# Sheaf phase of a graph network: three gather buffers instead of two, and a block's prefix scans moved into the next block's turn

## The chip, the core and the metric

The program runs on one core of a Trainium2 chip. The metric is the device time of one execution in microseconds. The engines are TensorE (PE), VectorE (DVE), ScalarE (ACT), GpSimd (POOL) and SyncE (SP); each works off its own instruction stream in order, and streams meet only at semaphores. DMAs are issued from the queues of SP, ACT and POOL.

## What is computed

A graph of 3125 nodes with 64 features and 100000 edges, sorted by destination, goes through four layers with a residual and a layer norm each. The change touches the third (the sheaf layer), whose edge part is, per edge from `row` (source) to `col` (destination), self loops included:

```python
Fve = _householder(_mlp(cat_ve, mlp1_w, mlp1_b, mlp2_w, mlp2_b))
Fue = _householder(_mlp(cat_ue, mlp1_w, mlp1_b, mlp2_w, mlp2_b))
xjr = xj.reshape(-1, D, H)
msg = jnp.einsum('eka,ekb,ebh->eah', Fve, Fue, xjr)
msg = msg * (dis[col] * dis[row])[:, None, None]
agg = jax.ops.segment_sum(msg.reshape(-1, D * H), col, num_segments=n)
```

`_mlp` is a two-layer network with a ReLU; `_householder` puts its six outputs into a unit lower triangular 4x4 matrix and takes the orthogonal factor of it.

## The kernel before

The kernel is a row of phases with a barrier of all engines between them. The sheaf phase (`sheaf_phase`) works in 25 blocks (`HB`) of 4096 edges: four quarters of the edge list with 1024 edges (`SBLK`) each, so that a block has 32 tiles (`TB`) of 128 edges. A block 0 before them does the self loops. For every block n:

- **SP** loads what belongs to destinations: `first_rows` (the table rows of edges that begin a run of one destination) and the masks `cont4` and `cont2` that say where a run goes on (`load`, 12 DMAs, lines 1494 to 1496). Buffers are double. `again` lets a load go only when the four scans of the block that used the masks are done (`scanned`), the destination scan too (`spread`), and PE has turned the rows (`rows_turned`).
- **POOL** gathers the 96 values of each edge's source node into `got_s[u]`: 32 indirect DMAs (line 1534), 128 rows each. It waits for the indices (`staged`) and for `messaged`, which DVE counts up when the messages of a block are done; with two buffers gather n can begin when the messages of block n-2 are done.
- **PE** turns `first_rows` into `pd` (line 1669); DVE spreads it along the edges with a scan (`along`, line 1570). PE then adds the destination part and the source part `zin` (ACT's copy from `got_s`, line 1735) in `pz`, ACT applies the ReLU (line 1731), PE computes the six entries of each matrix in `pp`, and ACT writes them out as `low` and `basis` (lines 1745 to 1749). This is `hidden_and_entries` on PE and `sources`, `hide`, `entries_out` on ACT.
- **DVE** computes the two orthogonal factors and the messages (`messages`): a first part up to line 1602, then `between`, in which the destination scan of block n+1 stands, then from line 1606 on a second part that needs the square roots from ACT (`roots`, line 1739). The second part ends with seven products and sums on 128x2048 elements, lines 1625 and 1630.
- **PE** turns the messages into `pin` in four pieces (`to_scan`, line 1707), **DVE** scans each piece (line 1655), **PE** turns the sums back into `pout` (line 1720), and **ACT** copies them out (line 1769) and stores them in `sums` (line 1773).

Within the body of block n, PE first does the rows and the entries of block n+1 and only then waits for the messages of n (`messaged`) and turns them; DVE scans the pieces of n at the end of the body of n; ACT does `sources`, `hide` and `entries_out` of n+1 and then copies the sums of n out. All this is written out by hand: the order of the code is the order on each engine. Steps between DVE's own instructions are kept by the semaphore `dv`.

Of the kernel before, what the change touches and what calls it, by code (L numbers as in the profile page):

```python
# [25 lines left out]
F = 64  # L26
# [1300 lines left out]
HB = QT // SB  # L1327
SBLK = SB * P
assert NC <= TB and HB % 2 == 1 and HB * SB == QT and 2 * H16 == M

# [85 lines left out]
def sheaf_phase(nc, io, dram, keep):  # L1416
# [6 lines left out]
    with phase(nc, "sh") as ph:  # L1423
        got_s = [ph.sb(f"got_s{u}", [P, TB, WS]) for u in range(2)]
        st_src = [ph.sb(f"st_src{u}", [P, SB, 4], I32) for u in range(2)]
        cont4 = [ph.sb(f"cont4{u}", [P, SBLK]) for u in range(2)]
        cont2 = [[ph.sb(f"cont2{g}_{u}", [P, SBLK]) for u in range(2)] for g in range(2)]
        first_rows = [ph.sb(f"first_rows{u}", [P, SB, 4, M]) for u in range(2)]
# [30 lines left out]
             "turned", "scanned", "backed", "copied", "stored", "rows_turned", "spread", "dv"))  # L1459
        got = [ph.sem(f"got{u}") for u in range(2)]  # L1460
        seq_in = [ph.sem(f"seq_in{u}") for u in range(2)]
# [7 lines left out]
        def loop(eng, body):  # L1469


            body(1, 1, 0)
            with eng.Fori(0, HB // 2 - 1) as it:
                body(it * 2 + 2, 0, it)
                body(it * 2 + 3, 1, it + 1)
            body(HB - 1, 0, HB // 2 - 1)
            body(HB, 1, HB // 2)

# [3 lines left out]
        @block.sync  # L1482
        def _(sp):
            for k in range(8):
                sp.dma_start(bias1[H16 * k:H16 * k + H16, :], column(io["L2_gnn_mlp1_b"])).then_inc(loaded, 16)
            sp.dma_start(bias2[:, :], row(io["mlp2_b"]).to_broadcast([P, 6])).then_inc(loaded, 16)
            sp.wait_ge(zero, 1)
            for k in range(8):
                sp.dma_start(w2[H16 * k:H16 * k + H16, 6 * k:6 * k + 6], io["mlp2_T"]).then_inc(loaded, 16)

            def load(b, at, u):
                for k in range(4):
                    of = dram["cont"][k:k + 1, ds(at, SBLK)]
                    sp.dma_start(first_rows[u][:, :, k, :], spread_d[k, b]).then_inc(rows_in[u], 16)
                    sp.dma_start(cont4[u][M * k:M * k + M, :], of.to_broadcast([M, SBLK])).then_inc(seq_in[u], 16)
                    sp.dma_start(cont2[k // 2][u][F * (k % 2):F * (k % 2) + F, :], of.to_broadcast([F, SBLK])).then_inc(seq_in[u], 16)

            load(0, 0, 1)
            load(1, SBLK, 0)
            at, done, masks = (sp.alloc_register(n) for n in ("sheaf_edges_at", "sheaf_blocks_done", "sheaf_masks_done"))  # L1500
            sp.reg_mov(at, SBLK)
            sp.reg_mov(done, 0)
            sp.reg_mov(masks, 0)

            def again(u):
                sp.reg_add(at, at, SBLK)
                sp.reg_add(done, done, 1)
                sp.reg_add(masks, masks, 4)
                n_done, n_masks = sp.snap(done), sp.snap(masks)
                sp.wait_ge(zero, 1)  # L1510
                sp.wait_ge(scanned, n_masks)
                sp.wait_ge(spread, n_done)
                sp.wait_ge(rows_turned, n_done)
                load(n_done + 1, sp.snap(at), u)

            with sp.Fori(0, (HB - 3) // 2):
                again(1)
                again(0)
            again(1)

        @block.gpsimd
        def _(pool):
            turn = pool.alloc_register("sheaf_turn")
            pool.reg_mov(turn, 0)

            def body(n, u, it):
                pool.reg_add(turn, turn, 1)
                now = pool.snap(turn)
                pool.wait_ge(ready, 1)
                pool.wait_ge(staged, now)  # L1530
                pool.wait_ge(messaged, now)
                for i in range(SB):
                    for k in range(4):
                        pool.indirect_dma_start(  # L1534
                            got_s[u][:, 4 * i + k, :], None, dram["sheaf_src"],
                            bass.IndirectOffsetOnAxis(st_src[u][:, i, k:k + 1].bitcast(U32), 0)).then_inc(got[u], 16)

            loop(pool, body)

        @block.vector  # L1540
        def _(dve):
# [17 lines left out]
            dve.wait_ge(ready, 2)  # L1559
            dve.sem_inc(messaged, 1)  # L1560

# [3 lines left out]

            def along(n, u, it):

                dve.wait_ge(seq_in[u], it * 128 + 128)
# [5 lines left out]
            def messages(n, u, s, between=lambda: None):  # L1574

# [47 lines left out]
                for k in range(4):  # L1623
                    b = ORDER[k]
                    s.do(dve.tensor_tensor(
                        t4 if k else m4,
                        got_s[u][:, :, 2 * H16 + H16 * b:2 * H16 + H16 * (b + 1)].rearrange("p t (o h) -> p t o h", o=1)
                        .to_broadcast([P, TB, 4, H16]), ga[:, :, :, k:k + 1].to_broadcast([P, TB, 4, H16]), ALU.mult))
# [9 lines left out]
            s.do(dve.tensor_copy(keep["loops"][:, :, :], msg[:, 0:NC, :]))  # L1638
            along(1, 1, 0)

            def body(n, u, it):
                dve.wait_ge(got[u], it * 512 + 512)
                if not is_block(n, HB - 1, HB):
                    stage(n + 1, u)
# [6 lines left out]
                messages(n, u, s, between)  # L1651
                assert s.n == PER
                for j, (k, h) in enumerate(PIECES):
                    dve.wait_ge(turned, n * 4 + j - 3)
                    dve.tensor_tensor_scan(run[k][h][:, :], cont2[k][u][:, 512 * h:512 * h + 512], pin[j % 2][:, :],  # L1655
                                           run[k][1 - h][:, 511:512], ALU.mult, ALU.add).then_inc(scanned, 1)
                    dve.wait_ge(scanned, n * 4 + j - 3)

            loop(dve, body)

        @block.tensor
        def _(pe):
            pe.wait_ge(loaded, 16 * 17)
            pe.wait_ge(ready, 2)

            def turn_rows(n, u, it):
                pe.wait_ge(rows_in[u], it * 64 + 64)
                for i in range(SB):
# [24 lines left out]
            hidden_and_entries(0, 0)  # L1693
            turn_rows(1, 1, 0)
            hidden_and_entries(1, 1)
            pe.sem_inc(copied, 1)

            def body(n, u, it):
                if not is_block(n, HB):
                    turn_rows(n + 1, 1 - u, it + (1 - u))  # L1700
                    hidden_and_entries(n + 1, 1 - u)
                pe.wait_ge(messaged, n + 2)

                def to_scan(j):
                    k, h = PIECES[j]
                    for i in range(4 * h, 4 * h + 4):
                        ins = pe.transpose(pin[j % 2][:, P * (i % 4):P * (i % 4) + P],  # L1707
                                           msg[:, 4 * i + 2 * k:4 * i + 2 * k + 2, :].rearrange("p t f -> p (t f)"),
                                           keep["ident"][:, :])
                    ins.then_inc(turned, 1)  # L1710

                to_scan(0)
                to_scan(1)
                for j, (k, h) in enumerate(PIECES):
# [6 lines left out]
                    ins.then_inc(backed, 1)  # L1721

            loop(pe, body)

        @block.scalar
        def _(act):
# [5 lines left out]

            def sources(n, u, it):
                act.wait_ge(got[u], it * 512 + 512)
                act.activation(zin[:, :, :], got_s[u][:, :, 0:M], ACT.Copy).then_inc(zined, 1)  # L1735

# [17 lines left out]
            roots(0)  # L1754
            sources(1, 1, 0)
            hide(1)
            entries_out(1)

            def body(n, u, it):
                roots(n)  # L1760
                if not is_block(n, HB):
                    sources(n + 1, 1 - u, it + (1 - u))
                    hide(n + 1)
                    entries_out(n + 1)
                if not is_block(n, 1):
# [6 lines left out]
                for k in range(4):  # L1772
                    act.dma_start(sums_d[k, n - 1], out_t[:, :, k, :]).then_inc(stored, 16)

            loop(act, body)
            act.wait_ge(stored, HB * 64)

# [318 lines left out]
```

## Time and profile before

| | us |
|---|---|
| median of three runs | 4936.68 (the fastest 4922.68) |
| profiled execution, its own time | 4946.43 |
| its span, first to last instruction | 4944.7 |
| sheaf phase in it | 3089.00 to 4538.29 |

Times in the rows below are microseconds from the span's start. The profile gives the busy time of each engine, its instructions in order of time, and for each idle stretch of an engine what ended it. A row such as `[19.83 <-DVEq L1631]` says that the engine stood idle for 19.83 us before the instruction, until DVE's sequencer had counted up a semaphore at line 1631. Rows with "x4" join neighbouring instructions of one line. The time that a POOL row shows is that of issuing an indirect DMA, not that of its transfer.

### The profile page before, as it was taken

How to read it: one execution, taken by the hardware profiler on the slowest of the kernel's cores; microseconds unless marked ns; L12 is line 12 of the kernel's file. 1: busy time of each engine (PE TensorE's matmuls, PEld its weight loads, DVE VectorE, ACT ScalarE, POOL GpSimd, SP SyncE). 2: the span in 40 equal slices, each digit the busy share in tenths (PEclk: the TensorE clock that was granted, in tenths of full speed). 3: DMA queues.
4: the chain of work that ended last, by engine and by line, in shares of the span. 5: the costliest groups of instructions: out<-in, count | busy, mean ns of one | idle time of the engine just before them, and what ended most of it. 6: DMA issues, size and time to landing. Idle time of an engine off the chain costs nothing. (4 is left out here: it accounts for less than half of the span.)

```text
span 4944.7 us, 54333 instructions
## 1 busy us (share of the span) xinstructions
PE 2709.2 (55%) x16582; PEld 1871.7 (38%) x16582; DVE 3214.9 (65%) x4727; ACT 1274.2 (26%) x1892; POOL 1995.8 (40%) x1835
## 2 busy tenths in 40 slices
PE   1056565556534777797996993233343333331476
PEld 1044344434312445465564661222222222221355
DVE  9476666766433788565564653676777676675796
ACT  0011111111102677253452550011111001110484
POOL 4577777777740121000000002766566666662000
PEclk9966666666656899898998995565555555555698
DMA  5166566655512886342341420344334433341242
GB/s 172 36 149 157 150 151 151 153 147 147 125 25 96 313 327 256 117 157 88 135 155 67 157 103 17 63 89 97 78 78 95 90 79 79 80 95 40 92 168 72
DMA packets 738055, 598.79 MB, mean 121 GB/s; under 512 B 486055, under 2 KB 676612, under 8 KB 714476
## 3 DMA queue, kind: packets, MB, share of 16 engines
q1 hardware_dynamic: 462650, 389.91, 26.8%
q0 software_dynamic: 64032, 141.68, 10.1%
q10 hardware_dynamic: 211282, 66.03, 5.7%
q8 instruction: 53, 0.87, 0.1%
q14 instruction: 38, 0.31, 0.0%
HBM read 396.80 MB, written 200.61 MB: 121 GB/s over the span
## 5 line engine op out<-in xcount | busy, mean ns | idle before, releaser
L1534 POOL DMA_INDIRECT sh_got_s<-sheaf_src,sh_st_src x800 | 893.0, 1116 | 482.6 <-issue 239.9
L486 POOL DMA_INDIRECT ms_got_s<-table_src,ms_st_src x800 | 848.9, 1061 | 336.2 <-issue 328.8
L1047 DVE CUSTOM_DVE_ANT_0 c_xs<-c_pa,c_logs 128x1024 f32<-128x1024 f32 (+1 forms) x400 | 379.0, 968 | 190.8 <-PE c_pa L1154 113.0
L126 POOL DMA_INDIRECT spread<-dst_tab,first_idx x25 | 24.3, 971 | 1130.1 <-DVEq L100 1122.8
L991 PE MATMUL c_pa<-c_esT,c_v 128*64 128x128 f32 (+1 forms) x5000 | 399.8, 286 | 85.7 <-DVE c_esT L1061 59.1
L973 PE MATMUL c_pa<-ident,c_xs 128*128 128x128 f32 x2500 | 369.5, 286 | 0.0
L1154 PE MATMUL c_pa<-c_kT,c_q_st 64*128 64x512 f32 (+1 forms) x800 | 341.3, 547 | 43.4 <-DVE c_peaks L1047 27.9
L991 PEld LDWEIGHTS c_pa<-c_esT,c_v 128*64 128x64 f32 (+1 forms) x5000 | 277.9, 138 | 224.1 <-issue 119.5
L1017 ACT ACTIVATE c_xs<-c_xs,c_neg 128x1536 f32<-128x1536 f32 x200 | 317.9, 1589 | 56.4 <-DVE c_neg L1056 56.0
L1157 PE MATMUL c_pa<-c_kT,c_q_st 64*128 64x512 f32 x600 | 323.7, 649 | 0.0
L614 PE MATMUL ms_pc<-ms_hot_l,ms_hot_x 128*125 128x256 bf16 (+1 forms) x1408 | 240.0, 342 | 150.4 <-DVE ms_hot_l L518 150.4
L614 PEld LDWEIGHTS ms_pc<-ms_hot_l,ms_hot_x 128*125 128x125 bf16 x1408 | 211.4, 207 | 285.5 <-issue 264.6
L535 DVE TENSOR_TENSOR ms_sums<-ms_pc,ms_sums 125x256 f32<-125x256 f32 x704 | 297.4, 422 | 27.7 <-DVE ms_run_max L559 9.6
L973 PEld LDWEIGHTS c_pa<-ident,c_xs 128*128 128x128 f32 x2500 | 276.0, 143 | 70.9 <-issue 70.7
L1011 ACT ACTIVATE c_esT<-c_pa 128x512 f32<-128x512 f32 (+1 forms) x400 | 203.7, 513 | 370.7 <-PE c_pa L973 370.1
L1061 DVE COPY c_esT<-c_pa 128x512 f32<-128x512 f32 x300 | 206.7, 689 | 135.9 <-PE c_pa L973 135.6
L1682 PE MATMUL sh_pz<-ident,sh_zin 128*128 128x128 f32 x416 | 89.0, 400 | 358.4 <-ACT sh_zin L1735 303.5
L1655 DVE TENSOR_TENSOR_SCAN sh_run<-sh_cont,sh_run,sh_pin 128x512 f32<-128x512 f32 x100 | 128.0, 1280 | 199.2 <-PE sh_pin L1707 193.2
L1682 PEld LDWEIGHTS sh_pz<-ident,sh_zin 128*128 128x128 f32 x416 | 82.8, 304 | 394.8 <-ACT sh_zin L1735 339.1
L1669 PE MATMUL sh_pd<-ident,sh_first_rows 128*128 128x128 f32 x200 | 49.1, 427 | 299.5 <-DMA sh_first_rows<-spread 299.5
L557 DVE TENSOR_TENSOR_SCAN ms_run_sum<-ms_cont,ms_run_sum,ms_h 128x512 f32<-128x512 f32 x50 | 64.2, 1284 | 227.2 <-ACT ms_h L676 227.2
L670 ACT ACTIVATE ms_gate<-ms_cont 128x512 f32<-128x512 f32 x50 | 31.5, 630 | 689.8 <-issue 282.9
(369 smaller groups left out, 5851.2 us busy)
## 6 DMA issues: line engine op xcount, KB each, us to landing
c_logs<-logs SPq DMA_DIRECT2D x75, 1562.5 KB, 6.4
prefix<-ms_sums SPq DMA_DIRECT2D x44, 1792.0 KB
logs<-c_logs SPq DMA_DIRECT2D x25, 1562.5 KB, 7.0
at_logs<-logs SPq DMA_DIRECT2D x25, 1562.5 KB
runs<-ms_out_t ACTq DMA_DIRECT2D x200, 128.0 KB
sh_cont<-cont SPq DMA_DIRECT2D x100, 256.0 KB, 6.4
sums<-sh_out_t ACTq DMA_DIRECT2D x100, 256.0 KB
ms_seq<-in_dst_seq SPq DMA_DIRECT2D x200, 64.1 KB
```

Of the source, the lines that this page charges most:

```text
L486: pool.indirect_dma_start(got_s[u][:, i, q, :], None, dram["table_src"], bass.IndirectOffsetOnAxis(st_src[u][:, i, q:q + 1].bitcast(U32), ...
L535: dve.tensor_tensor(sums[u][:, at:at + 2, :], pc[j % 4][0:ND5 * HI, 2 * g:2 * g + 2, :], base.to_broadcast([ND5 * HI, 2, LOW]), ALU.add).t ...
L614: ins = pe.matmul(pc[j % 4][0:ND5 * HI, i:end, :], hot_x[k % 2][:, 4 * h + i, 0:ND5 * HI], hot_l[k % 2][:, 4 * h + i, :].rearrange("p (o n ...
L973: ins = pe.transpose(self.pa[0:m, 4 + g % 3, P * j:P * j + P], self.xs[i % self.ring][:, P * k:P * k + m], ident)
L991: ins = pe.matmul(self.pa[lo:lo + F, 7, 0:P], self.v[0:m, k, :], self.esT[0:m, k, :], start=(k < 2), stop=(k >= NC - 2), tile_position=(0, ...
L1011: act.activation(to, of, ACT.Copy).then_inc(self.even, 1)
L1017: act.activation(part, part, ACT.Exp, bias=self.neg[i % self.unroll][:, 0:1], accum_out=self.parts[:, ds(c * 2 + h, 1)]).then_inc(self.exp ...
L1047: dve.tensor_tensor_reduce(xs[:, lo:lo + m], scores(b, lo, m), logs[:, lo:lo + m], 1.0, -3e38, ALU.add, ALU.max, self.peaks[:, b:b + 1]).t ...
L1061: dve.tensor_copy(to, of).then_inc(self.odd, 1)
L1154: ins = pe.matmul(pa[:, 2 * (b % 2), 0:min(m, SW)], q[0:F, :], kT[0:F, lo:lo + min(m, SW)], start=True, stop=True, tile_position=(0, 0))
L1157: ins = pe.matmul(pa[:, 2 * (b % 2) + 1, 0:m - SW], q[F:P, :], kT[F:P, lo + SW:lo + m], start=True, stop=True, tile_position=(F, 0))
L1534: pool.indirect_dma_start(got_s[u][:, 4 * i + k, :], None, dram["sheaf_src"], bass.IndirectOffsetOnAxis(st_src[u][:, i, k:k + 1].bitcast(U ...
```

## The change

`got_s` gets three buffers (`RING`), and so does the mask `cont2`, which the scans now need for longer; the other buffers stay double. `messaged` begins at 2 instead of 1, so that gather n waits for the messages of block n-3. DVE does the four scans of block n-1 in the middle of the body of block n (in `between`, behind the destination scan); a last call does those of block 25. PE's steps that feed the scans and turn the sums back (`sums_back`) and ACT's copies and stores (`sums_out`) are put in the body of n accordingly, ahead of the entries of block n+1. SP's load of block m waits for the scans of block m-3 and for the destination scan and the turned rows of block m-2. The loops are unrolled six blocks deep (`TURN`), since two and three buffers alternate. The instructions of a block and their shapes are the same.

```diff
+RING = 3
+TURN = 2 * RING
...
-        got_s = [ph.sb(f"got_s{u}", [P, TB, WS]) for u in range(2)]
+        got_s = [ph.sb(f"got_s{r}", [P, TB, WS]) for r in range(RING)]
...
             load(0, 0, 1)
-            load(1, SBLK, 0)
+            load(1, SBLK, 2)
+            sp.wait_ge(spread, 1)
+            sp.wait_ge(rows_turned, 1)
+            load(2, 2 * SBLK, 3)
...
+            def following(c):
...
+                sp.wait_ge(scanned, n_pieces)
                 sp.wait_ge(spread, n_done)
                 sp.wait_ge(rows_turned, n_done)
-                load(n_done + 1, sp.snap(at), u)
+                load(n_done + 1, sp.snap(at), c)
...
-            dve.sem_inc(messaged, 1)
+            dve.sem_inc(messaged, RING - 1)
...
+            def scans(c, it):
+                n, r = number(c, it), c % RING
+                for j, (k, h) in enumerate(PIECES):
+                    dve.wait_ge(turned, n * 4 + j - 3)
+                    dve.tensor_tensor_scan(run[k][h][:, :], cont2[k][r][:, 512 * h:512 * h + 512], pin[j % 2][:, :],
+                                           run[k][1 - h][:, 511:512], ALU.mult, ALU.add).then_inc(scanned, 1)
+                    dve.wait_ge(scanned, n * 4 + j - 3)
...
                 def between():
                     if not is_block(n, HB):
-                        along(n + 1, 1 - u, it + (1 - u))
+                        along(c + 1, it)
+                    if not is_block(n, 1):
+                        scans(c - 1, it)
...
+            def body(c, it):
+                n = number(c, it)
+                if not is_block(n, HB):
+                    turn_rows(c + 1, it)
+                if not is_block(n, 1):
+                    sums_back(number(c - 1, it))
+                if not is_block(n, HB):
+                    hidden_and_entries(number(c + 1, it), (c + 1) % 2)
+                pe.wait_ge(messaged, n + RING)
+                to_scan(0)
+                to_scan(1)
...
+            def body(c, it):
+                n = number(c, it)
+                roots(n)
+                if not is_block(n, 1):
+                    sums_out(number(c - 1, it))
+                if not is_block(n, HB):
+                    sources(c + 1, it)
+                    hide(number(c + 1, it))
+                    entries_out(number(c + 1, it))
```

On DVE, the kernel before has this in the middle of block 2 (`sh_of_dst` is the destination scan, `sh_q` the start of the second part; REGISTER_ALU and ISA rows are the bookkeeping of waits):

```order
L1602 RECIPROCAL sh_inverse<-sh_dots 128x128
L73 REGISTER_ALU
L1568 ISA
L1570 SCALAR_TENSOR_TENSOR sh_of_dst<-sh_cont,sh_of_dst,sh_pd 128x1024
L1606 TENSOR_TENSOR sh_q<-sh_basis,sh_rn 128x128x4
```

and the changed kernel this, in the same place (`sh_run` are the scans of pieces):

```order
L1622 RECIPROCAL sh_inverse<-sh_dots 128x128
L73 REGISTER_ALU
L1590 SCALAR_TENSOR_TENSOR sh_of_dst<-sh_cont,sh_of_dst,sh_pd 128x1024
L1664 ISA
L1665 SCALAR_TENSOR_TENSOR sh_run_0<-sh_cont_2,sh_run_1,sh_pin 128x512
L1664 REGISTER_ALU
L1665 SCALAR_TENSOR_TENSOR sh_run_1<-sh_cont_2,sh_run_0,sh_pin 128x512
L1664 REGISTER_ALU
L1665 SCALAR_TENSOR_TENSOR sh_run_0<-sh_cont_2,sh_run_1,sh_pin 128x512
L1665 SCALAR_TENSOR_TENSOR sh_run_1<-sh_cont_2,sh_run_0,sh_pin 128x512
L1626 TENSOR_TENSOR sh_q<-sh_basis,sh_rn 128x128x4
```

The four scans have come between the first and the second part; they are those of the block before. On PE, the body of block 2 before (`sh_pd` the rows, `sh_pz` and `sh_pp` the entries of block 3, `sh_pin` and `sh_pout` the messages and sums of block 2):

```order
L1669 MATMUL sh_pd<-ident,sh_first_rows 128x128 x8
L1676 ISA
L1678 MATMUL sh_pz<-sh_of_dst,ident 128x512 x2
L1682 MATMUL sh_pz<-ident,sh_zin 128x128 x8
L1685 REGISTER_ALU
L1687 REGISTER_ALU
L1688 MATMUL sh_pp<-sh_brow,sh_ones 128x384
L1690 MATMUL sh_pp<-sh_w,sh_hz 128x48 x8
L1707 MATMUL sh_pin<-ident,sh_msg 128x128 x8
L1715 ISA
L1707 MATMUL sh_pin<-ident,sh_msg 128x128 x4
L1720 MATMUL sh_pout<-ident,sh_run_0 128x128 x4
```

and in the changed kernel the part of it between the rows and the entries of block 3:

```order
L1697 MATMUL sh_pd<-ident,sh_first_rows 128x128 x8
L1736 ISA
L1729 MATMUL sh_pin<-ident,sh_msg 128x128 x4
L1741 MATMUL sh_pout<-ident,sh_run_0 128x128 x4
L1736 REGISTER_ALU
L1729 MATMUL sh_pin<-ident,sh_msg 128x128 x4
L1741 MATMUL sh_pout<-ident,sh_run_1 128x128 x4
L1736 REGISTER_ALU
L1741 MATMUL sh_pout<-ident,sh_run_0 128x128 x4
L1741 MATMUL sh_pout<-ident,sh_run_1 128x128 x4
L1704 REGISTER_ALU
L1706 MATMUL sh_pz<-sh_of_dst,ident 128x512 x2
```

The pieces and sums, now those of block 1, stand ahead of the entries of block 3; behind the entries come, as the last rows of the body, the first eight transposes into `sh_pin` for block 2.

## Rows read from the trace of the kernel before

**Rows 1.** Windows, sheaf phase: us; PE, PEld, DVE, ACT, POOL busy; clock; DMA.
```profile
3089.00:4538.30 1449.30, 505.90 (x1984) 370.87 (x1984) 1013.09 (x946) 156.29 (x307) 893.02 (x800) 0.57 0.39 82
```
**Rows 2.** Waits in the sheaf phase: us in total, times, longest.
```profile
ACT sh_zin L1735 <- DMA sh_got_s<-sheaf_src,sh_st_src: 602.5, 25, 35.5
...
POOL sh_got_s L1534 <- DVEq L1631: 226.0, 12, 23.3
...
DVE sh_run L1655 <- PE sh_pin L1707: 193.2, 41, 17.1
DVE sh_of_dst L1570 <- PE sh_pd L1669: 143.5, 20, 8.4
```
**Rows 3.** Groups by line, POOL and DVE: busy, mean ns, idle before.
```profile
L1534 POOL DMA_INDIRECT sh_got_s<-sheaf_src,sh_st_src x800 | 893.0, 1116 | 482.6 <-issue 239.9
...
L1570 DVE TENSOR_TENSOR_SCAN sh_of_dst<-sh_cont,sh_of_dst,sh_pd 128x1024 f32<-128x1024 f32 x25 | 58.7, 2347 | 164.5 <-PE sh_pd L1669 143.5 <-DMA sh_cont<-cont 20.7 <-DVE sh_inverse L1602 0.2
```
**Rows 4.** Timeline of POOL: first issues of gathers 1, 2, 3, 6, 7, 10, 11, 12.
```profile
3101.58 1.01 POOL L1534 DMA_INDIRECT sh_got_s<-sheaf_src,sh_st_src  x1 [16.76 <-DVE sh_st_src L1563]
...
3151.97 0.94 POOL L1534 DMA_INDIRECT sh_got_s<-sheaf_src,sh_st_src  x1 [0.30 <-issue]
...
3201.56 0.94 POOL L1534 DMA_INDIRECT sh_got_s<-sheaf_src,sh_st_src  x1 [0.30 <-issue]
...
3373.40 0.94 POOL L1534 DMA_INDIRECT sh_got_s<-sheaf_src,sh_st_src  x1 [19.83 <-DVEq L1631]
...
3422.44 0.94 POOL L1534 DMA_INDIRECT sh_got_s<-sheaf_src,sh_st_src  x1 [0.30 <-issue]
...
3592.05 0.94 POOL L1534 DMA_INDIRECT sh_got_s<-sheaf_src,sh_st_src  x1 [18.58 <-DVEq L1631]
...
3627.55 2.02 POOL L1534 DMA_INDIRECT sh_got_s<-sheaf_src,sh_st_src  x1 [0.30 <-issue]
...
3629.87 2.02 POOL L1534 DMA_INDIRECT sh_got_s<-sheaf_src,sh_st_src  x1 [0.30 <-issue]
...
3641.51 0.94 POOL L1534 DMA_INDIRECT sh_got_s<-sheaf_src,sh_st_src  x1 [0.30 <-issue]
...
3702.30 0.94 POOL L1534 DMA_INDIRECT sh_got_s<-sheaf_src,sh_st_src  x1 [19.83 <-DVEq L1631]
```
**Rows 5.** Timeline of DVE: scans of pieces of block 8, two products of block 9.
```profile
3592.48 5.40 DVE L1655 TENSOR_TENSOR_SCAN sh_run<-sh_cont,sh_run,sh_pin 128x512 f32<-128x512 f32 x4 [1.27 <-PE sh_pin L1707]
...
3626.46 2.29 DVE L1625 TENSOR_TENSOR sh_term<-sh_got_s,sh_g 128x2048 f32<-128x2048 f32 x1
3628.78 2.29 DVE L1630 TENSOR_TENSOR sh_msg<-sh_msg,sh_term 128x2048 f32<-128x2048 f32 x1
```
**Rows 6.** Instructions on the tile `got_s`: shortest, median and longest in ns.
```profile
L1625 DVE TENSOR_TENSOR sh_term<-sh_got_s,sh_g x78: 2291/2293/2294, 3129.0 to 4516.6; 128x2048 f32<-128x2048 f32 x78
```
**Rows 7.** Timeline of ACT: from gather 10 landed to the last write of `basis`.
```profile
3642.81 1.06 ACT L1735 ACTIVATE sh_zin<-sh_got_s 128x1024 f32<-128x1024 f32 x1 [34.45 <-DMA sh_got_s<-sheaf_src,sh_st_src]
...
3655.09 0.31 ACT L1749 ACTIVATE sh_basis<-sh_pp 128x64 f32<-128x64 f32 x1
```
**Rows 8.** Timeline of SP and PE: a load's first issue, its rows turned.
```profile
3598.12 0.40 SPq L1494 DMA_DIRECT2D sh_first_rows<-spread  x1
...
3613.37 1.97 PE L1669 MATMUL sh_pd<-ident,sh_first_rows 128*128 128x128 f32 x8 [13.51 <-DMA sh_first_rows<-spread]
```
**Rows 9.** Timeline of the phase's end: last issue, block 25, next phase.
```profile
4459.47 0.94 POOL L1534 DMA_INDIRECT sh_got_s<-sheaf_src,sh_st_src  x1 [0.30 <-issue]
...
4488.68 0.33 DVE L1585 TENSOR_TENSOR sh_cross<-sh_low 128x128 f32<-128x128 f32 x1
...
4498.72 0.69 DVE L1606 TENSOR_TENSOR sh_q<-sh_basis,sh_rn 128x512 f32<-128x512 f32 x1 [0.54 <-ACT sh_rn L1739]
...
4521.38 1.97 PE L1707 MATMUL sh_pin<-ident,sh_msg 128*128 128x128 f32 x8 [30.55 <-DVEq L1631]
...
4538.29 1.32 SPq L1795 DMA_DIRECT2D sn_edge_rows<-sums  x3
```

More of the change, by code:

```diff
@@ L1328 @@
 SBLK = SB * P
+RING = 3
+TURN = 2 * RING
+assert HB % TURN == 1 and HB > TURN
 assert NC <= TB and HB % 2 == 1 and HB * SB == QT and 2 * H16 == M
@@ L1459, in sheaf_phase @@
              "turned", "scanned", "backed", "copied", "stored", "rows_turned", "spread", "dv"))
-        got = [ph.sem(f"got{u}") for u in range(2)]
+        got = [ph.sem(f"got{r}") for r in range(RING)]
         seq_in = [ph.sem(f"seq_in{u}") for u in range(2)]
@@ L1469, in loop, with number, side, ring @@
         def loop(eng, body):
[L1472 to L1477, printed above, removed]
+            body(1, 0)
+            with eng.Fori(0, HB // TURN - 1) as it:
+                for c in range(2, TURN + 2):
+                    body(c, it)
+            for c in range(2, TURN + 2):
+                body(c, HB // TURN - 1)
+        def number(c, it):
+            return it * TURN + c
+        def side(c, it):
+            return c % 2, it * (TURN // 2) + (c - 1) // 2
+        def ring(c, it):
+            return c % RING, it * (TURN // RING) + (c - 1) // RING
         def is_block(n, *blocks):
@@ L1524, in _ @@
             pool.reg_mov(turn, 0)
-            def body(n, u, it):
+            def body(c, it):
+                u, r = c % 2, c % RING
                 pool.reg_add(turn, turn, 1)
@@ L1572, in along, with messages @@
                 dve.wait_ge(spread, n)
-            def messages(n, u, s, between=lambda: None):
+            def messages(n, r, s, between=lambda: None):
                 dve.wait_ge(filled, n * 5 + 5)
@@ L1638, in _ @@
             s.do(dve.tensor_copy(keep["loops"][:, :, :], msg[:, 0:NC, :]))
-            along(1, 1, 0)
-            def body(n, u, it):
-                dve.wait_ge(got[u], it * 512 + 512)
+            along(1, 0)
+            def scans(c, it):
[6 more added lines that the diff above has]
+            def body(c, it):
+                n, (r, turns) = number(c, it), ring(c, it)
+                dve.wait_ge(got[r], turns * 512 + 512)
                 if not is_block(n, HB - 1, HB):
-                    stage(n + 1, u)
+                    stage(n + 1, c % 2)
                 def between():
                     if not is_block(n, HB):
-                        along(n + 1, 1 - u, it + (1 - u))
+                        along(c + 1, it)
+                    if not is_block(n, 1):
+                        scans(c - 1, it)
                 s = Steps(dve, dv, n * PER + 1)
-                messages(n, u, s, between)
+                messages(n, r, s, between)
                 assert s.n == PER
[L1653 to L1657, printed above, removed]
             loop(dve, body)
+            scans(TURN + 1, HB // TURN - 1)
         @block.tensor
@@ L1693, in _, with to_scan, sums_back @@
             hidden_and_entries(0, 0)
-            turn_rows(1, 1, 0)
+            turn_rows(1, 0)
             hidden_and_entries(1, 1)
             pe.sem_inc(copied, 1)
[L1698 to L1713, printed above, removed]
+            def to_scan(j):
+                k, h = PIECES[j]
+                for i in range(4 * h, 4 * h + 4):
+                    ins = pe.transpose(pin[j % 2][:, P * (i % 4):P * (i % 4) + P],
+                                       msg[:, 4 * i + 2 * k:4 * i + 2 * k + 2, :].rearrange("p t f -> p (t f)"),
+                                       keep["ident"][:, :])
+                ins.then_inc(turned, 1)
+            def sums_back(n):
                 for j, (k, h) in enumerate(PIECES):
@@ L1731, in hide, with sources @@
                 act.activation(hz[:, :, :], pz[:, :, :], ACT.Relu, bias=bias1[:, 0:1]).then_inc(hidden, 1)
-            def sources(n, u, it):
-                act.wait_ge(got[u], it * 512 + 512)
-                act.activation(zin[:, :, :], got_s[u][:, :, 0:M], ACT.Copy).then_inc(zined, 1)
+            def sources(c, it):
+                r, turns = ring(c, it)
+                act.wait_ge(got[r], turns * 512 + 512)
+                act.activation(zin[:, :, :], got_s[r][:, :, 0:M], ACT.Copy).then_inc(zined, 1)
             def roots(n):
@@ L1754, in _, with sums_out @@
             roots(0)
-            sources(1, 1, 0)
+            sources(1, 0)
             hide(1)
             entries_out(1)
[L1759 to L1764, printed above, removed]
+            def sums_out(n):
                 if not is_block(n, 1):
```

50 lines of the change are left out of this document (28 added, 22 removed).

## The prediction

> **What bounds the kernel now.** I read the windows by stage first. The sheaf phase lasts 1449.3 us (3089.00 to 4538.29) and nothing else in the program is touched; in it no engine is busy throughout: DVE 1013 us, POOL 893, PE 506, ACT 156 [rows 1]. A phase of 25 like blocks in which the two busiest engines have 70% and 62% is bound by something that passes between them, so the waits came next [rows 2]. ACT waits 602.5 us for gathered rows: the gather is what everything stands behind. POOL, which issues it, waits 226.0 us in only 12 waits, 18.8 us each, for DVE's line 1631, the count `messaged` that frees a gather buffer. DVE waits 193.2 us for its piece of `pin` and 143.5 us for `pd` [rows 2, 3].
>
> The timeline of POOL shows the rhythm [rows 4]. Gather 10 begins at 3592.05 and gather 11 at 3641.51 right behind it, without a wait; gather 11 ends at 3682.47 (3702.30 less the 19.83 of waiting); then POOL stands still until DVE frees a buffer. So with two buffers two gathers run back to back and then both buffers are held: one wait to each pair of blocks, 110.25 us a pair.
>
> The two gathers of a pair do not take equally long: 49.46 us and 40.96, for the same 32 issues. An issue is 0.94 us and 0.30 to the next, 1.245 together, 39.8 for 32; that is gather 11. Gather 10 lies beside DVE's seven products (lines 1625, 1630, 2.29 us each), and there one issue takes 2.02 us and the next comes 2.32 us later [rows 4, 5]: one issue to a product, where 1.245 would do. That costs 7 x 1.08 = 7.6 us, and the shorter products of the block the rest. The sums agree: (893.0 + 239.9) / 25 = 45.3 us a gather [rows 3], the mean of 49.5 and 41.0 (45.25). Gather 11 escapes because POOL is waiting while DVE multiplies.
>
> **The change part by part.**
> *Third gather buffer.* It removes POOL's 12 waits: the gather of block n waits for the messages of n-3 and for `st_src`, which DVE fills at the start of the body of block n-2. Both lie more than 30 us back at POOL's pace below. What is late next is POOL itself. It then issues without a stop, so every gather, and not every second one, lies beside one whole block of DVE's products. I therefore take the longer price for all: 49.5 us a gather, the start-to-start distance of gathers 10 and 11. Bounds: 49.04 (gathers 6 to 7) and 50.39 (1 to 2, at the phase's start) [rows 4]. The same 32 issues, waits and registers remain, so nothing else is added on POOL.
>
> *Does DVE keep up?* A block with no wait is 32.7 us (first instruction at 4488.68, last product done as PE takes it up at 4521.38) [rows 9], four scans of pieces 5.7 (5.40 plus gaps) [rows 5], the scan of destinations 2.35 [rows 3]: 40.8, of which 1013 us over 26 blocks, 39.0, is busy [rows 1]. Under 49.5, so DVE waits 8.7 us a block for the gather, and what it does inside that is free. Moving four scans between `sized` and `rooted` costs nothing beside this: the same instructions, and they now cover ACT's root too.
>
> *DVE's waits for `pin`.* PE's transposes of messages stand behind the entries of the next block, which wait for its gather; in every second block DVE waited for them, 17.1 us at the longest [rows 2]. Now these scans come in the middle of the next block, some 12 us behind the landing that both need. The 193.2 us go, but into the wait for the gather, not out of the time.
>
> *Row loads, SP.* A load is issued at 3598.12 and its rows are turned from 3613.37 on, 15.3 us later, for which PE and DVE wait [rows 8]. The load of block n+2 now waits for the scans of n-1, in the middle of the body of n, and is wanted in the middle of n+1: 49.5 less the 8.1 of both scans = 41 us of lead. The 143.5 us go in the same way. SP's order of 12 issues a load stays; it is queued behind the three waits that it had.
>
> *PE and ACT.* PE puts the sums of n-1 in front of the entries of n+1, ACT the four copies and the four stores in front of `sources(n+1)`. By DVE's clock in a block (start 0) the scans end at about 10.0 (4488.68 to 4498.72) + 2.4 + 5.7 = 18 [rows 3, 5, 9], copies and stores a few us later, and the next gather lands 49.5 - 12.6 = 37 after the start: a cover of over 10 us. From the landing on, the chain is zin, entries, `basis` written: 3642.81 to 3655.40, 12.6 us [rows 7], unchanged.
>
> *Start and tail.* Gathers 1 and 2 start alike in both; gather 3 begins at 3201.56 [rows 4]. 23 gathers at 49.5 from there end at 3201.56 + 1138.5 - 0.3 = 4339.8 instead of 4460.41 (4459.47 and 0.94). Behind the last issue come landing 1.6 (gather 10: from 3641.51 less 0.30 to 3642.81), chain 12.6, a block of 32.7, the scans of block 24, now inside it, 5.7, and from 4521.38 to the next phase 16.9 [rows 4, 7, 9]: 69.5, against 77.9 before (4460.41 to 4538.29), because DVE is no longer late there. The phase ends at 4409.3, 129.0 us earlier.
>
> **A rule weighed.** The row is that issues beside two-input products on DVE come 2.32 us apart, and that these products last 2291 to 2294 ns, all 78 of the `term` products, and start 2.32 apart beside POOL's issues [rows 4 to 6]. The Trainium skill ("SBUF — State Buffer", "Who interferes with whom") says that a tensor_tensor was not seen to stall descriptor generation, though two SBUF inputs contend with a GpSimd instruction that reads SBUF; by the first half a gather would stay at 41 us and the sum would be the first rival below. The same section calls the shared port a lock in which whoever is first blocks the other; by that DVE would also be held by POOL, the second rival. The trace shows POOL held and DVE not.
>
> **The sum.** The profiled execution took 4946.43 us; less 129.0 is 4817.4. It lies 9.75 above the median of the runs shown, 4936.68; I take off half of that: 4812. What a measurement tells from no change is about 2%, here 4838, so a saving under 99 us would not show.
>
> **The rivals.**
> 1. *Products do not hold POOL when it runs freely.* Then a gather is 41.3 us with its gap, DVE's 40.8 just under it; the phase ends at 3201.56 + 23 x 41.3 - 0.3 + 69.5 = 4220.7, 318 earlier: 4624. For it only gather 11's 41 us, and that had no product beside it; against it the 2.32 us beside gather 10 [rows 4], which comes from the products, not from the wait before. 0.04.
> 2. *Slower: POOL holds DVE.* Each of some 25 two-input instructions in a DVE block could wait for an issue in flight, 0.94 us at most: 40.8 + 23.5 = 64.3 a block, 23 x 64.3 in place of 23 x 49.5 gives 340 more than the sum: 5152. It decides from 55.1 us a block, where 3201.56 + 23P - 0.3 + 69.5 is 4538.29, so from 0.6 us an instruction. For it: POOL is now beside every DVE block. Against: the products beside gather 10 show no longer time and no longer gap [rows 5, 6]. 0.05.
> 3. *The new order puts the landing chain on DVE's path*: ACT's sources stand behind copies and stores that need DVE's scans. If that left the 12.6 us uncovered, a block would be 40.8 + 12.6 = 53.4, the phase 23 x 3.9 = 90 longer than in the sum: 4902, within 2%. Against: the 10 us of cover worked out above, and that PE and ACT do not wait for the messages of n before the entries of n+1. 0.11.
>
> **How the numbers follow.** The forecast has 0.80. Its own range: 49.04 to 50.39 a gather is -11 to +20 us, a tail like before +8, the fastest run shown 14 under the median: 4787 to 4840. For 8 in 10 I widen it to 4770, for products that hold POOL somewhat less, and to 4870, towards the third rival; left out are 0.04 + 0.05 and most of 0.11. Faster by over 2%: 0.80 less 0.03 for the end above 4838, plus 0.04 = 0.81; within 2%: 0.03 + 0.11 = 0.14; slower 0.05.
>
> **What would show it.** In the changed profile: POOL's waits for `messaged` gone, gathers 49 to 50 us apart from start to start, issues at 2.32 us beside the products in every block; DVE's waits for `pin` and `pd` near nothing, and in their place a wait of some 9 us a block at its first instruction, for `basis`; the phase some 1320 us long. Gathers at 41 us or products over 2.3 us would say that the first or second rival holds; POOL waiting for DVE again, that DVE's block is longer than 49.5, and then the forecast is wrong.

## The result, and the profile after

The changed kernel took 4807.22 us, the median of four runs (4797.32 to 4808.93). Against the kernel before on the same chip that is a ratio of 0.9747, with a 95% interval of 0.9715 to 0.978: 2.5% faster. The forecast was 4812. Two of the four executions of the kernel before there were disturbed (5045.63 and 5893.92 us); the comparisons, here and below, leave such runs out.

The first view is the windows of the changed kernel, the sheaf phase and what follows it (us, busy time and instructions of each engine, granted clock, DMA share, GB/s):

```profile
core 0: us, PE busy (x) PEld busy (x) DVE busy (x) ACT busy (x) POOL busy (x), PEclk, DMA share, GB/s
3089.00:4399.91 1310.91, 488.20 (x1984) 379.60 (x1984) 1015.53 (x946) 156.35 (x307) 984.52 (x800) 0.58 0.44 90
4399.91:4806.10 406.19, 238.98 (x2089) 176.17 (x2089) 301.72 (x505) 210.71 (x259) 23.58 (x25) 0.81 0.29 103
```

The phase begins at the same microsecond and takes 1310.91 us where it took 1449.30 [rows 1]: 138.4 less, and the whole span is 138.6 less (4944.7 to 4806.1). All of the gain lies in this phase. DVE does the same work in it (1013 and 1016 us); POOL, with the same 800 issues, is busy 91.5 us longer.

The waits in the phase, then the groups of the gather and the scans, after:

```profile
ACT sh_zin L1770 <- DMA sh_got_s<-sheaf_src,sh_st_src: 435.5, 25, 36.5
...
POOL sh_got_s L1554 <- issue: 243.5, 799, 0.3
...
DVE sh_cross L1605 <- ACT sh_basis L1784: 212.6, 26, 12.2
...
POOL sh_got_s L1554 <- DVE sh_st_src L1583: 16.7, 1, 16.7
```

```profile
L1554 POOL DMA_INDIRECT sh_got_s<-sheaf_src,sh_st_src x800 | 984.5, 1231 | 260.2 <-issue 243.5 <-DVE sh_st_src L1583 16.7
...
L1665 DVE TENSOR_TENSOR_SCAN sh_run<-sh_cont,sh_run,sh_pin 128x512 f32<-128x512 f32 x100 | 127.9, 1279 | 15.8 <-PE sh_pin L1729 8.0 <-DVE sh_inverse L1622 0.2
...
L1590 DVE TENSOR_TENSOR_SCAN sh_of_dst<-sh_cont,sh_of_dst,sh_pd 128x1024 f32<-128x1024 f32 x25 | 58.6, 2346 | 6.5 <-DVE sh_inverse L1622 6.5
```

POOL's twelve waits for messages (226.0 us, [rows 2]) are gone; one wait of 16.7 us is left, for the first indices. DVE's waits for `pin` and `pd`, 193.2 and 143.5 us, are 8.0 and nothing. In their place stands one wait a block at DVE's first instruction: 212.6 us for `basis`, in 26 waits.

The timeline of POOL after: gather 3 begins at 3201.71, 11 at 3591.20, 12 at 3641.95, and the last row is the last issue of gather 25. Below it, DVE beside gather 11:

```profile
3201.71 2.02 POOL L1554 DMA_INDIRECT sh_got_s<-sheaf_src,sh_st_src  x1 [0.30 <-issue]
...
3591.20 2.02 POOL L1554 DMA_INDIRECT sh_got_s<-sheaf_src,sh_st_src  x1 [0.30 <-issue]
...
3632.64 2.02 POOL L1554 DMA_INDIRECT sh_got_s<-sheaf_src,sh_st_src  x1 [0.30 <-issue]
3634.97 2.02 POOL L1554 DMA_INDIRECT sh_got_s<-sheaf_src,sh_st_src  x1 [0.30 <-issue]
...
3641.95 2.02 POOL L1554 DMA_INDIRECT sh_got_s<-sheaf_src,sh_st_src  x1 [0.30 <-issue]
...
4328.27 2.02 POOL L1554 DMA_INDIRECT sh_got_s<-sheaf_src,sh_st_src  x1 [0.30 <-issue]
```

```profile
3631.55 2.29 DVE L1645 TENSOR_TENSOR sh_term<-sh_got_s,sh_g 128x2048 f32<-128x2048 f32 x1
3633.88 2.29 DVE L1650 TENSOR_TENSOR sh_msg<-sh_msg,sh_term 128x2048 f32<-128x2048 f32 x1
...
3655.76 0.33 DVE L1605 TENSOR_TENSOR sh_cross<-sh_low 128x128 f32<-128x128 f32 x1 [9.81 <-ACT sh_basis L1784]
```

One issue to a product, 2.32 us apart, in every block. Such an issue, which ends 0.82 us after the DVE instruction beside it (3634.66 after 3633.84), is called held below. Gathers 3 to 25 begin 49.03 us apart in the mean (single ones 46.0 to 52.5). Of the 704 issue spacings of gathers 3 to 24, 157 are over 2.2 us, 7.1 to a gather: the seven products and sums of a block.

### The profile page after: what moved, and what is told of

It reads as the page before. It is cut to its first block and busy times, and to the rows that moved or that the text cites. A ratio compares the mean times of both kernels' runs of the same rounds, so it can differ in the third digit from the quotient of the medians.

```text
span 4806.1 us, 54034 instructions
## 1 busy us (share of the span) xinstructions
PE 2685.9 (56%) x16582; PEld 1878.5 (39%) x16582; DVE 3217.3 (67%) x4727; ACT 1274.5 (27%) x1892; POOL 2079.9 (43%) x1835
## 5 line engine op out<-in xcount | busy, mean ns | idle before, releaser
L1554 POOL DMA_INDIRECT sh_got_s<-sheaf_src,sh_st_src x800 | 984.5, 1231 | 260.2 <-issue 243.5
L1729 PE MATMUL sh_pin<-ident,sh_msg 128*128 128x128 f32 x400 | 101.9, 423 | 298.7 <-DVE sh_run L1665 278.5
L1154 PEld LDWEIGHTS c_pa<-c_kT,c_q_st 64*128 64x128 f32 x800 | 138.0, 193 | 183.0 <-issue 132.5
```

What stands on the lines that cost most here:

```text
L1154: ins = pe.matmul(pa[:, 2 * (b % 2), 0:min(m, SW)], q[0:F, :], kT[0:F, lo:lo + min(m, SW)], start=True, stop=True, tile_position=(0, 0))
L1554: pool.indirect_dma_start(got_s[r][:, 4 * i + k, :], None, dram["sheaf_src"], bass.IndirectOffsetOnAxis(st_src[u][:, i, k:k + 1].bitcast(U ...
```

## The experiments

Each was run in three rounds against the kernel before on the same chip (medians of it: 4935.41 us for the first four, 4938.46 for the next three, 4935.74 for the last two). Edits are against the changed kernel.

**The third buffer alone.** `got_s` and `cont2` keep three buffers; scans, copies out and loads go back to their old places, so the scans of n stand at the end of the body of n.

```diff
-                    if not is_block(n, 1):
-                        scans(c - 1, it)
...
+                scans(c, it)
...
-                if not is_block(n, 1):
-                    sums_back(number(c - 1, it))
...
+                sums_back(n)
```

> Three gather buffers, but scans, TensorE's and ScalarE's order, the masks and SP's load rule as before. Theory (the phase goes at POOL's pace once POOL never waits): POOL has no wait on the messages, gathers are 49 to 50 us apart; DVE keeps its wait for pd of some 7 us a block, but 40.8 + 7.5 = 48.3 still fits under 49, so nearly the whole gain is there: 4805 to 4835 us. Rival (the gain comes from DVE's waits for pin and pd that the moved scans take away): no more than a quarter of the gain, 4900 to 4940.

Measured: 4815.19 us, ratio 0.9743 (0.9716 to 0.9769), which can't be told from the whole change. Its waits in the phase:

```profile
POOL sh_got_s L1551 <- issue: 243.6, 799, 0.3
...
DVE sh_of_dst L1587 <- PE sh_pd L1692: 152.5, 20, 9.9
...
DVE sh_run L1662 <- PE sh_pin L1724: 48.7, 39, 15.0
...
DVE sh_cross L1602 <- ACT sh_basis L1777: 21.7, 2, 11.3
```

POOL waits no more for messages and gathers are 48.79 us apart. DVE still waits for `pd` and `pin`, and these waits cost nothing: they take the place of the wait for `basis`, which is 21.7 us and not 212.6. What the moved scans add shows at the end alone: from the last issue (ends 4328.52) to the next phase (4408.18) 79.7 us pass here, 69.6 in the changed kernel. The phase ends 8.3 us later for it, less than the intervals can part.

**The moved scans alone.** The order of the changed kernel with two gather buffers.

```diff
-        got_s = [ph.sb(f"got_s{r}", [P, TB, WS]) for r in range(RING)]
+        got_s = [ph.sb(f"got_s{r}", [P, TB, WS]) for r in range(2)]
...
-            dve.sem_inc(messaged, RING - 1)
+            dve.sem_inc(messaged, 1)
...
-                pe.wait_ge(messaged, n + RING)
+                pe.wait_ge(messaged, n + 2)
```

> The scans, TensorE's, ScalarE's and SP's order of the changed kernel, with two gather buffers. Theory: POOL waits for the messages again, but shorter, since a block's messages are now done 14.2 + 40.8 = 55 us after its gather's last issue; two gathers take 55 + 46 = 101 us, 50.5 a block, 23 x 1.5 = 35 above the changed kernel: 4830 to 4860. Rival (the third buffer is what counts): as before, 4910 to 4940. Rival (only the scans count): as the changed kernel, 4800 to 4812.

Measured: 4848.39 us, ratio 0.982 (0.9793 to 0.9846): 1.8% where the whole change gives 2.5%. Its waits:

```profile
DVE sh_cross L1605 <- ACT sh_basis L1784: 228.5, 25, 17.4
...
POOL sh_got_s L1554 <- DVE sh_st_src L1583: 117.5, 13, 16.7
```

Gathers are 51.39 us apart, where the kernel before needed 110.25 a pair (55.1). The second row names the copy of indices that DVE makes right behind the last sum, but that copy is for the next gather; by the code what POOL waits for is `messaged`, the count that frees the buffer. (16.7 us of it are the first indices, as in the other kernels.) With the scans out of its end, a block has its messages done sooner and the buffer comes free sooner; POOL's wait for a free buffer is about half as long (100.8 us for 226.0). The two parts of the change attack the same wait, so their gains don't add up.

**A longer DVE block, and a longer hold.** Two edits that lengthen DVE's block by the same 4.6 us. The first does the reduction that writes `g` three times (one input in SBUF), the second the product for k = 1 three times (two inputs in SBUF); both compute the same.

```diff
+                s.do(dve.tensor_reduce(g[:, :, :], gprod[:, :, :, :].rearrange("p t a (b k) -> p t (a b) k", k=4), AX.X, ALU.add))
+                s.do(dve.tensor_reduce(g[:, :, :], gprod[:, :, :, :].rearrange("p t a (b k) -> p t (a b) k", k=4), AX.X, ALU.add))
```

> The changed kernel with the reduction that makes g done three times in each block: 2 x 2.32 = 4.6 us more of DVE, by instructions with one SBUF input. Theory: DVE has some 8 us to spare a block and POOL is not held by a reduction, so only the tail grows: 4807 to 4816 us, gathers 49 us apart. Rival (DVE sets the pace): 25 x 4.6 = 116 more, 4923.

```diff
-                for k in range(4):
+                for k, adds in ((0, 0), (1, 0), (1, 0), (1, 1), (2, 1), (3, 1)):
...
-                    if k:
+                    if adds:
```

> The changed kernel with the product for k = 1 done three times in each block: 2 x 2.32 = 4.6 us more of DVE, by instructions with two SBUF inputs. Theory (each such product lets through one issue where 1.245 us would do): 2 x 1.08 = 2.2 us more a gather, 24 x 2.2 + 4.6 in the tail = 57 more, 4855 to 4870, gathers 51.2 us apart. Rival (DVE sets the pace): 116 more, 4923. Rival (what holds POOL is not the inputs of the product): as with the reduction, 4807 to 4816.

Measured: 4791.91 us, ratio 0.9704 (0.9677 to 0.9731), with the reductions; 4859.61, ratio 0.9834 (0.9808 to 0.986), with the products. Of the reductions one more row of the waits, and of each kernel the group of the gather:

```profile
DVE sh_cross L1605 <- ACT sh_basis L1786: 84.9, 25, 9.8
```

```profile
L1554 POOL DMA_INDIRECT sh_got_s<-sheaf_src,sh_st_src x800 | 966.5, 1208 | 260.4 <-issue 243.6 <-DVE sh_st_src L1583 16.7
```

```profile
L1554 POOL DMA_INDIRECT sh_got_s<-sheaf_src,sh_st_src x800 | 1036.3, 1295 | 260.2 <-issue 243.5 <-DVE sh_st_src L1583 16.7
```

Two more reductions come out of the wait for `basis` (212.6 to 84.9 us) and cost no time: DVE's length does not set the pace. Two more products cost 1.85 us a gather (49.03 to 50.88, expected 2.16), all of it in POOL's issues. The first is a miss all the same: 15 us below the changed kernel, and below what either theory said. The traces tell where most of that lies. The first product of a block and the first issue beside it, in the changed kernel and with three reductions:

```profile
3629.23 2.29 DVE L1645 TENSOR_TENSOR sh_msg<-sh_got_s,sh_g 128x2048 f32<-128x2048 f32 x1
3629.91 2.43 POOL L1554 DMA_INDIRECT sh_got_s<-sheaf_src,sh_st_src  x1 [0.30 <-issue]
```

```profile
3621.61 2.29 DVE L1647 TENSOR_TENSOR sh_msg<-sh_got_s,sh_g 128x2048 f32<-128x2048 f32 x1
3622.65 2.07 POOL L1554 DMA_INDIRECT sh_got_s<-sheaf_src,sh_st_src  x1 [0.30 <-issue]
```

The issue begins 1.04 us into the product where it began 0.68 in, and so it is held for less: 2.07 us and not 2.43. The two added reductions last 4.65 us, which is no whole number of free issues at 1.25, so the issues meet the products shifted. Over all issues of the 22 gathers the time above 1.25 us in spacings over 2.2 us is 166 us (153 of them) in place of 180 (157): the 14 us that these gathers gain. In the profiled execution the phase's first issue also comes 5 us earlier (over all the runs it lies between 3097 and 3107); why is open.

**`g` in PSUM.** From block 1 on the reduction writes `g` into `pd`'s PSUM bank, which is free by then, so that the four products with gathered rows have one input in SBUF. The three sums keep two.

```diff
-                s.do(dve.tensor_reduce(g[:, :, :], gprod[:, :, :, :].rearrange("p t a (b k) -> p t (a b) k", k=4), AX.X, ALU.add))
-                ga = g[:, :, :].rearrange("p t (a b) -> p t a b", b=4)
+                gt = pd[:, 0:512].rearrange("p (t a) -> p t a", a=16) if not is_block(n, 0) else g[:, :, :]
+                s.do(dve.tensor_reduce(gt, gprod[:, :, :, :].rearrange("p t a (b k) -> p t (a b) k", k=4), AX.X, ALU.add))
+                ga = gt.rearrange("p t (a b) -> p t a b", b=4)
```

> The changed kernel with g, the small second input of the four products with the gathered rows, written to a PSUM bank instead of SBUF (the bank of pd, free at that time; block 0 as before). DVE's instructions and their number are the same, but these four have one SBUF input now; the three sums of msg and term keep two. Theory (a product with two SBUF inputs holds POOL's issue): four products fewer hold it, 4 x 1.08 = 4.3 us less a gather, 23 x 4.3 = 99 less: 4700 to 4725 us, gathers 44.7 us apart. Rival (any long product of DVE holds POOL): no change, 4795 to 4815.

Measured: 4690.47 us, ratio 0.9503 (0.9483 to 0.9523), 10 below the range of the theory; gathers 44.22 us apart, 44.7 expected. One reason why the gain is larger is that the first hold of a block, beside a product, had cost 1.5 us or more (2.43 and 0.30 less 1.25) and not the 1.08 of the sum. The groups, and the timeline of DVE and POOL beside one product and one sum:

```profile
L1554 POOL DMA_INDIRECT sh_got_s<-sheaf_src,sh_st_src x800 | 865.9, 1082 | 260.3 <-issue 243.5 <-DVE sh_st_src L1583 16.8
...
L1651 DVE TENSOR_TENSOR sh_msg<-sh_msg,sh_term 128x2048 f32<-128x2048 f32 x78 | 181.0, 2320 | 2.7
...
L1646 DVE TENSOR_TENSOR sh_term<-sh_got_s,sh_pd 128x2048 f32<-128x2048 f32 x75 | 171.5, 2286 | 2.6
```

```profile
3640.07 2.29 DVE L1646 TENSOR_TENSOR sh_term<-sh_got_s,sh_pd 128x2048 f32<-128x2048 f32 x1
3641.16 0.95 POOL L1554 DMA_INDIRECT sh_got_s<-sheaf_src,sh_st_src  x1 [0.30 <-issue]
3642.40 2.34 DVE L1651 TENSOR_TENSOR sh_msg<-sh_msg,sh_term 128x2048 f32<-128x2048 f32 x1
3642.41 0.95 POOL L1554 DMA_INDIRECT sh_got_s<-sheaf_src,sh_st_src  x1 [0.31 <-issue]
3643.67 1.89 POOL L1554 DMA_INDIRECT sh_got_s<-sheaf_src,sh_st_src  x1 [0.30 <-issue]
```

The product, as long as ever, no longer holds the issue beside it (0.95 us); the sum still does (1.89). The issue between them, which begins 0.01 us after the sum, is free, and the sum takes 2.34 us in place of 2.29. This is so for 44 of the 65 sums beside gathers 3 to 24: whichever comes first goes first. So what holds POOL is the second SBUF input. The Trainium skill ("SBUF — State Buffer", "Who interferes with whom") says that a DVE instruction with two SBUF inputs contends with a GpSimd instruction that reads SBUF, and one with a single SBUF input does not; this run agrees, if the issue of a gather, whose indices `st_src` lie in SBUF, counts as such a reader. The same section's remark that tensor_tensor was not seen to stall descriptor generation does not hold here: 2.32 us from issue to issue against 1.25.

**The sums on TensorE.** `g` back in SBUF; the four products go to four tiles, and the transposes to `pin` become matmuls with the identity that add the four up in PSUM (64 a block for 16). The three sums on DVE go.

```diff
+        parts = [msg] + [ph.sb(f"part{v}", [P, TB, F]) for v in range(3)]
...
-                    if k:
+                    if k and not own:
...
+                    for v, part in enumerate(parts):
+                        ins = pe.matmul(pin[j % 2][:, P * (i % 4):P * (i % 4) + P],
+                                        part[:, 4 * i + 2 * k:4 * i + 2 * k + 2, :].rearrange("p t f -> p (t f)"),
+                                        keep["ident"][:, :], start=v == 0, stop=v == len(parts) - 1)
```

> The changed kernel without the three sums of msg and term: the four products go to four tiles, and TensorE adds them up in PSUM as it turns them (64 matmuls of 128x128 a block in place of 16 transposes). DVE loses 3 x 2.32 = 7.0 us a block. Theory: three holds fewer, 3 x 1.08 = 3.2 us less a gather, 23 x 3.2 + 7 in the tail = 81 less: 4715 to 4740, gathers 45.8 us apart. Rival (DVE sets the pace): 25 x 7 = 175 less, 4632. Rival (TensorE's 48 more matmuls, some 18 us a block, make DVE wait for its pieces until it is the bound): 4800 or more.

Measured: 4743.72 us, ratio 0.9609 (0.9589 to 0.9629), 4 us above what was expected; gathers 46.02 us apart. Three holds fewer, 3.0 us a gather less. DVE's wait for `pin`:

```profile
DVE sh_run L1668 <- PE sh_pin L1733: 182.1, 53, 5.4
```

That is hidden, for POOL waits for nothing but the first indices (16.8 us).

**Both.** `g` in PSUM and the sums on TensorE, the two edits above together: no big instruction with two SBUF inputs is left.

> Both edits: g in PSUM and the sums on TensorE, so that none of the seven long products has two SBUF inputs or is left. Theory: a gather goes at 32 x 1.245 and the short products, some 41.5 us; 23 x 7.5 + 7 = 180 less than the changed kernel: 4615 to 4650 us. Rival (TensorE's pieces bind): above 4660, with DVE or POOL waiting for them.

Measured: 4701.14 us, ratio 0.9522 (0.9504 to 0.954). The theory missed, and the time is its rival's (above 4660, with DVE and POOL waiting): this is no faster than `g` in PSUM alone. Gathers 2 to 11 do take 40.2 to 42.0 us to the next one's start, the later ones 41.7 to 50.1. Its waits, and ACT in the middle of the phase:

```profile
DVE sh_run L1669 <- PE sh_pin L1734: 189.6, 53, 5.3
...
ACT sh_zin L1775 <- issue: 130.9, 22, 6.8
...
POOL sh_got_s L1555 <- DVE sh_st_src L1584: 66.9, 16, 16.8
```

```profile
3632.72 0.60 ACT L1804 ACTIVATE sh_out_t<-sh_pout 128x512 f32<-128x512 f32 x1 [0.81 <-PE sh_pout L1746]
3633.47 6.47 ACTq L1808 DMA_DIRECT2D sums<-sh_out_t  x4
3639.99 1.06 ACT L1775 ACTIVATE sh_zin<-sh_got_s 128x1024 f32<-128x1024 f32 x1 [6.67 <-issue]
```

The copy of the gathered rows stands behind ACT's own four stores, whose issue takes 6.47 us. In the changed kernel, at 49 us a gather, these stores were issued long before the rows came:

```profile
3626.03 5.58 ACTq L1803 DMA_DIRECT2D sums<-sh_out_t  x4
3643.13 1.06 ACT L1770 ACTIVATE sh_zin<-sh_got_s 128x1024 f32<-128x1024 f32 x1 [17.26 <-DMA sh_got_s<-sheaf_src,sh_st_src]
```

At 41 they are in the way, and POOL waits for DVE again, for the copy of the indices that DVE makes at a block's start. Whether the stores or the waits for `pin` bind, this run alone can't tell.

**Both, stores last.** The same, with the four stores issued behind `entries_out` of the next block.

```diff
+            def store(n):
...
                     entries_out(number(c + 1, it))
+                if not is_block(n, 1):
+                    store(number(c - 1, it))
```

> The kernel with both edits (g in PSUM, sums on TensorE), in which ScalarE issues the four stores of a block's sums behind the entries of the next block instead of ahead of its copy of the gathered rows. Theory: with both edits POOL would do 40.5 us a gather, and the later blocks' 44 came from ScalarE: zin waited up to 6.7 us for nothing but the stores' issue, and DVE behind it. With the stores last DVE's block of some 40 us and POOL's 41 go on side by side: 4640 to 4670 us, gathers 41 to 42 us apart to the end. Rival (DVE's waits for TensorE's pieces, 7.6 us a block, bind by themselves): as with both edits, 4695 to 4705.

Measured: 4629.63 us (4616.6 to 4637.09), ratio 0.9371 (0.9349 to 0.9393), 10 below the range: the fastest of all, and it computes the whole. Its phase, its gather and DVE's wait for `pin`:

```profile
3089.00:4229.62 1140.62, 727.67 (x4784) 652.35 (x4784) 840.54 (x871) 153.85 (x307) 788.79 (x801) 0.79 0.54 104
```

```profile
L1555 POOL DMA_INDIRECT sh_got_s<-sheaf_src,sh_st_src x800 | 788.2, 985 | 260.3 <-issue 240.5 <-DVE sh_st_src L1584 19.2 <-DVEq L1654 0.6
```

```profile
DVE sh_run L1669 <- PE sh_pin L1734: 180.9, 53, 6.9
```

Gathers are 40.9 us apart to the end (32 free issues at 1.25 are 40.0), and no spacing is over 2.2 us. DVE waits for `pin` as before (180.9 us for 189.6), so that wait was not what bound, and the rival falls. The cause of the miss before was ACT's stores, and POOL's issues bind again, now without long holds.

**Half of the sums.** `g` in PSUM, two part tiles, 32 matmuls a block; two sums stay on DVE, stores as in the changed kernel.

```diff
+                    base = parts[k // 2] if own else msg
+                    adds = k % 2 if own else k
...
+                    if adds:
+                        s.do(dve.tensor_tensor(base[:, :, :], base[:, :, :], term[:, :, :], ALU.add))
```

> g in PSUM, and only the last of the three sums on TensorE: two tiles of partial sums, two sums of msg and term left on DVE, 32 matmuls a block. Theory: one hold fewer than with g in PSUM alone, 44.2 - 1.1 = 43.1 us a gather, 23 x 1.1 + 2 = 27 less than its 4690: 4655 to 4675 us. Rival (TensorE's pieces or ScalarE's stores bind as in the kernel with both edits): 4690 to 4705.

Measured: 4699.27 us, ratio 0.952 (0.9502 to 0.9537). The time is the rival's, but its cause is not: POOL waits for nothing. Gathers are 44.57 us apart, though one hold fewer is left than with `g` in PSUM alone (44.22). The two sums of a block and the issues beside them:

```profile
3650.38 2.29 DVE L1655 TENSOR_TENSOR sh_msg<-sh_msg,sh_term 128x2048 f32<-128x2048 f32 x1
3650.78 2.71 POOL L1555 DMA_INDIRECT sh_got_s<-sheaf_src,sh_st_src  x1 [0.30 <-issue]
...
3657.34 2.29 DVE L1655 TENSOR_TENSOR sh_part<-sh_part,sh_term 128x2048 f32<-128x2048 f32 x1
3657.53 2.92 POOL L1555 DMA_INDIRECT sh_got_s<-sheaf_src,sh_st_src  x1 [0.30 <-issue]
```

Both issues begin soon after a sum and end 0.82 us after it. Over the 22 gathers, 44 issues are more than 2.38 us from start to start, 2.96 in the mean: 1.7 lost in each, 75 us in all. With `g` in PSUM alone 65 issues are held by sums, but they begin later in them and lose 1.0 each, 68 in all. A link of an unbroken chain of products costs 1.07 (2.32 less 1.25). A hold costs what is left of the instruction when the issue begins, so the number of holds alone does not price it.

## Why the prediction was right, point by point

- *Third buffer: POOL never waits, every gather beside a block of products.* As said, and the third buffer alone shows it. The size was a little off: 49.5 us a gather was forecast, and the mean is 49.03. Over 22 distances that is 10.3 us, and the last issue ended at 4330.29, 9.5 before the 4339.8 of the sum. This term makes up the difference between 129.0 and 138.4 us. It was no odd stretch that was taken for all: in the kernel before, the eleven distances without a wait from gather 4 on are 49.0 to 50.0 us. But the sum priced all seven holds alike, at 1.08, and the first of a block costs more. In the kernel before, the issue beside a block's first product began within 0.07 us of the product's start in 10 of the 13 blocks that had one there, and took some 3.04 us (the rows below this list); in the changed kernel 20 of 25 begin 0.67 in and take 2.43. That is worth about 0.35 us a gather, an estimate from these rows; the rest was not taken apart.
- *The sum.* That 4812 lies within 5 us is in part luck. The 129.0 us left 4817.4, and the half of 9.75 taken off for a slow profiled execution hid half of the gather's error: the changed kernel's own profiled execution (4807.9) lies 0.7 from its median.
- *DVE keeps up.* DVE's wait for `basis` is 8.2 us a block (212.6 / 26), forecast 8.7. Two added reductions went into it without cost.
- *The waits for `pin` and `pd` go into the gather's wait, not out of the time.* Shown by the third buffer alone, which keeps 201 us of them at no loss. So "costs nothing beside this" was right of the moved scans too, but what they give without the third buffer, 1.8%, was not worked out.
- *Tail.* 69.6 us (4330.29 to 4399.91), forecast 69.5; without the moved scans 79.7, before 77.9. Its parts fit as well: 2.6 us to the copy of the landed rows (forecast 1.6), 12.6 for the chain (12.6), 37.8 for the block with the scans (38.4), 16.6 for the rest (16.9).
- *Rival 1, products do not hold POOL.* Fell: seven held issues a gather, and added products add to them. Its 41 us a gather come only when the second SBUF input is taken away from the products and the sums are gone.
- *Rival 2, POOL holds DVE.* Fell in its size: the products last 2.29 us as before, and DVE is busy 2.4 us longer in the phase.
- *Rival 3, the landing chain uncovered behind ACT's queue.* Not at 49 us a gather, and so not here: the stores' issue ends at 3631.61, 11.5 us before the copy of the rows begins, a cover of "over 10" as forecast. It is what stopped the kernel with both edits, where a gather took 41, until the stores were moved.

The kernel before, first product of block 9 and the issue beside it:

```profile
3624.13 2.29 DVE L1625 TENSOR_TENSOR sh_msg<-sh_got_s,sh_g 128x2048 f32<-128x2048 f32 x1
3624.20 3.04 POOL L1534 DMA_INDIRECT sh_got_s<-sheaf_src,sh_st_src  x1 [0.30 <-issue]
```

## What to carry to other kernels

When a buffer is added so that an issuing engine need not wait, work out that engine's pace beside everything that will now run next to it, since that pace, not the free one, is the new bound; and count each cause of a wait once, for two cures of the same wait don't add up. Where indirect DMAs are issued beside long two-input work on VectorE, put the small input into PSUM or let TensorE do the sum: here the first brought the ratio from 0.9747 to 0.9503, the second to 0.9609, and both with the stores moved to 0.9371. After each bound that falls, look again at what stands in front of the next copy on the other queues, such as a row of stores that was harmless at the slower pace.

## What the runs showed of the hardware that was not expected

- An indirect DMA's issue is held by an instruction with two SBUF inputs of 2.29 us, and not by one as long with one input in PSUM (1.89 and 0.95 us, in the timeline of `g` in PSUM). In all the traces together, 1192 issues begin beside such an instruction, 0.05 us or more after its start. All are held: 1181 end 0.81 to 0.83 us after its end, and the other 11, one a trace, stand before a copy of DVE's after block 0 and end 1.26 us after. So the cost goes from 1.07 us for a link of a chain to 2.1 for an issue that begins at the start (3.04 for 0.94). That it is the reading of the indices which is held was not tried apart.
- There is a small hold the other way. With `g` in PSUM, 44 issues begin 0.01 to 0.03 us after a sum; none of them is held, and the sum beside it takes 2.34 us where the other sums take 2.29. That is 0.05 us an instruction, far from the 0.6 at which rival 2 decides.
- With the added matmuls TensorE's granted clock rose. In the phase of the fastest kernel it is 0.79 of full speed in the mean (the upper level, 2.4 GHz, is 1), with PE busy 728 us of 1141; in the changed kernel it is 0.58, not far above the lower level (1.2 GHz, 0.5), with PE busy 488 us of 1311.
